# The stores of the experts' result tiles begun by ScalarE instead of SyncE, in a graph layer with a mixture of experts

## The chip, the cores and the metric

The kernel runs on one core of one Trainium2 chip. Its time is the device time of one execution in microseconds (us), as the median over the runs. The engines of the core are TensorE (PE), VectorE (DVE), ScalarE (ACT), GpSimd (POOL) and SyncE (SP), which only begins transfers. Each goes through its own list of instructions in order; they meet at semaphores.

## The reference

Two layers over 6250 nodes with 256 features (float32) and 106250 edges, sorted by destination. The first is a graph layer on the normalised rows, the second a feed-forward layer in which each row goes to 2 of 8 experts:

```python
h = xn @ W_eff.T                                  # W_eff: small weights set to 0
msg = edge_weight[:, None] * h[src]
mask0 = (norm(msg, axis=1) < 0.1 * mean_norm) & ~(locked[dst] | (src == dst))
x = x + segment_sum(where(mask0, 0, msg), dst) + b

xn = layernorm(layernorm(x)) * gamma + beta
top_vals, top_idx = top_k(xn @ Wr + br, 2);  w = softmax(top_vals)
for e in range(8):
    y_e = gelu(xn @ W1[e] + b1[e]) @ W2[e] + b2[e]    # 256 -> 512 -> 256
    y = y + y_e * w_full[..., e, None]
x = x + y
```

## The kernel before

The kernel has three blocks. The first two read the inputs, prune W, make a table of the edges' tiles and compute all rows of h, which go to memory. The third, from about 310 us on, does the rest, and all that follows is about it.

**Columns.** The nodes are 49 windows of 128; seven windows are a chunk, and there are seven chunks. The edges are 831 tiles of 128. A *column* is one pair of an edge tile and a window: 132 of them in a chunk, 924 in all (TOTAL). In each column ACT makes weights (`keep`, L1064), DVE a weighted one-hot from them (`hots`, L1356), and PE adds S times G into the sums of the chunk's windows (`add_up`, L1165), where G holds gathered rows of h. POOL gathers the rows by indirect transfers, eight edge tiles (a lot) at a time, into a ring of 40 tiles (`gather_lot`, L1005); a lot's place is free when PE has used it. When a lot is due DVE makes its coefficients (`lot`, L1336 to L1343), and ACT's keep waits for these. ACT's results stand in 11 slots and DVE's in 11 slots, so ACT can be 11 columns ahead of DVE, and DVE 11 ahead of PE. Every twelve columns each engine reads the next tile and window numbers into registers (L839).

**The end of a chunk.** Behind its last column DVE adds the sums to the chunk's rows (`evict`, L1364), takes statistics at column 3 of the following chunk (`stats`, L1369), ACT the root at 6 (`std`, L1070), then rows are normalised and routed; DVE chooses the experts at column 33 (`choose`) and assigns the places at 38 (`assign`, L1433), upon which POOL scatters the rows in the order of their experts (`scatter`, L1017).

**Tiles of the experts.** Each chunk gives 22 tiles of 128 rows for one expert each, 154 in all. Tile n of chunk c begins at column T, which is 54, 59, 64, ... columns behind the first column of the chunk that follows: `TURN_AT[n] = COL0[c + 1] + MOE_AT + PACE * (n - FIRST[c])`, with MOE_AT 54 and PACE 5. Its steps are bound to columns: SP loads the rows and the expert's W1 at T-8 (L951, L955), PE transposes at T (L1205), DVE scales at T+4 (L1456), PE computes the hidden values at T+6 (`into_hidden`, L1216), ACT the gelu at T+10 (`gelu`, L1101), PE the output at T+12 (`out_of_hidden`, L1229), DVE adds the bias into `yrow` at T+16 (`finish`, L1467, semaphore y_down), and SP stores that tile at T+17 (L960, semaphore y_out). yrow has two slots: finish of tile n+2 waits for the store of tile n. POOL's `gather_outputs` (L1030) waits for all stores of a chunk and fetches each node's two result rows, which DVE combines (`combine`, L1479). The last chunk's tiles come after column 924, when no more columns are summed.

**The order on an engine** is what its loop over g writes out: for each column g the steps whose number it is, one after another, waits included. On SP these are, per g, the store of a chunk's rows, the loads ahead, the loads of the tile at T-8 (each with waits for PE: turned4 and hid_up, three buffers), the store of the tile at T+17, and the transfers for the combine (L966, L976). On ACT they are keep(g), the root, normalisation and copies of the routing, the exponent, and gelu.

Of the kernel before, what the change touches and what calls it, by code (L numbers as in the profile page):

```python
# [12 lines left out]
P = 128  # L13
# [23 lines left out]
def gnn_moe_kernel(nc, x, src, dst, edge_weight, node_lock, W, b, gamma, beta, Wr, br, W1, b1, W2, b2, out):  # L37
# [38 lines left out]
    HID_AT, OUT_AT, LATE = PACE + 1, 2 * PACE + 2, 4  # L76
    MTILES = [2 * n + EXPERTS for n in SIZES]
    FIRST = [sum(MTILES[:c]) for c in range(CHUNKS + 1)]
    CHUNK_OF = [c for c in range(CHUNKS) for _ in range(MTILES[c])]
# [17 lines left out]
    ys_dram = [nc.dram_tensor(f"slot_outputs{c}", (MTILES[c] * P, D), F32).ap() for c in range(CHUNKS)]  # L97

    with ExitStack() as ctx:
# [623 lines left out]
        with ExitStack() as c2:  # L723
# [41 lines left out]
            yrow = sb2("yrow", [P, 2, D])  # L765
# [62 lines left out]
            y_out = [sem2(f"y_out{s}") for s in range(2)]  # L828
# [44 lines left out]
            def tiles_at(g, offset):  # L873
                return [n for n in range(FIRST[CHUNKS]) if TURN_AT[n] + offset == g]
# [8 lines left out]
            with nc.Block() as block:  # L883
                @block.sync
                def _(sp):
                    sp.wait_ge(tab_out, 16)
                    sp.dma_start(tab[0:1, :, :], tab_dram.rearrange("(a c) n -> a c n", a=1)).then_inc(tab_in, 16)
                    chunks = EXPERTS * HC
                    sp.dma_start(param_rows[0:chunks, :], b1.rearrange("e (c h) -> (e c) h", h=P)).then_inc(params_in, 16)
                    sp.dma_start(param_rows[chunks:chunks + KC, :], gamma.rearrange("(c k) -> c k", k=P)  # L890
                                 ).then_inc(params_in, 16)
                    sp.dma_start(param_rows[chunks + KC:RPAR, :], beta.rearrange("(c k) -> c k", k=P)
                                 ).then_inc(params_in, 16)
                    sp.dma_start(br_b[:, :], br.rearrange("(a d) -> a d", a=1).to_broadcast([P, EXPERTS])
                                 ).then_inc(params_in, 16)
                    sp.dma_start(Wr_sb[:, :, :], Wr.rearrange("(c k) e -> k c e", k=P)).then_inc(params_in, 16)

                    gen_chunks = sp.value_load(rounds_i[0:1, 0:1], min_val=1, max_val=GROUPS)
                    with sp.Fori(0, gen_chunks) as c:
                        sp.wait_ge(gen_ev, c + 1)  # L900
                        sp.dma_start(lockc[:, 0, 0:GROUP * P].rearrange("p (a w e) -> p a w e", a=1, e=P),
                                     lock_dram[bass.ds(c * GROUP, GROUP), :].rearrange("(a w) e -> a w e", a=1)
                                     .unsqueeze(0).to_broadcast([P, 1, GROUP, P])).then_inc(gen_lock, 16)
                    sp.wait_ge(gen_done, 1)
                    sp.dma_start(acc_dram.rearrange("(w p) d -> p w d", p=P), acc[:, 0:WINDOWS, :]).then_inc(rows_kept, 16)

                    def lock_row(c):
                        sp.dma_start(lockc[:, c % 2, 0:SIZES[c] * P],
                                     lock_dram[STARTS[c]:STARTS[c + 1], :].rearrange("(a w) e -> a (w e)", a=1)
                                     .to_broadcast([P, SIZES[c] * P])).then_inc(lock_in[c % 2], 16)  # L910

                    def rows_of(c):
                        return acc_dram[STARTS[c] * P:STARTS[c + 1] * P, :].rearrange("(w p) d -> p w d", p=P)

                    def load_rows(c):
                        sp.dma_start(xc[:, c % 2, 0:SIZES[c], :], rows_of(c)).then_inc(xc_in[c % 2], 16)

                    lock_row(0)
                    lock_row(1)
                    sp.wait_ge(rows_kept, 16)  # L920
                    load_rows(0)
                    load_rows(1)
                    sp.dma_start(w2_sb.rearrange("p (a d) -> p a d", d=D),
                                 W2.rearrange("e (c k) d -> k (e c) d", k=P)).then_inc(out_weights_in, 16)
                    sp.dma_start(b2_b[:, :, :].rearrange("p e d -> p (e d)"),
                                 b2.rearrange("(a e) d -> a (e d)", a=1).to_broadcast([P, EXPERTS * D])
                                 ).then_inc(out_weights_in, 16)
                    sp.wait_ge(zeros_set, 1)
                    for s in range(2):
                        sp.dma_start(xs_dram[s].rearrange("(t p) d -> p t d", p=P),  # L930
                                     xg[:, 0:1, :].to_broadcast([P, XBUF // P, D])).then_inc(zeroed, 16)

                    experts = []
                    for g in range(END):
                        for c in chunks_at(g, 1):
                            sp.wait_ge(evicted, c + 1)
                            sp.dma_start(rows_of(c), xc[:, c % 2, 0:SIZES[c], :]).then_inc(xc_out, 16)
                        for c in chunks_at(g, 26):
                            if c + 2 < CHUNKS:
                                lock_row(c + 2)  # L940
                                sp.wait_ge(normed, STARTS[c + 1])
                                sp.wait_ge(xc_out, 16 * (c + 1))
                                load_rows(c + 2)
                        for n in tiles_at(g, -8):
                            c = CHUNK_OF[n]
                            if n == FIRST[c]:
                                sp.wait_ge(sent, 32 * STARTS[c + 1])
                            if n >= XS:
                                sp.wait_ge(turned4, n - XS + 1)
                            row = (n - FIRST[c]) * P  # L950
                            sp.dma_start(xrow[:, n % XS, :], xs_dram[c % 2][row:row + P, :]).then_inc(x_in4[n % XS], 16)  # L951
                            expert = expert_of(sp, n, experts)
                            if n >= XS:
                                sp.wait_ge(hid_up, n - XS + 1)
                            sp.dma_start(w1_now[:, n % XS].rearrange("p c (a h) -> p c a h", a=1),  # L955
                                         W1.rearrange("e (c k) h -> k c e h", k=P)[:, :, bass.ds(expert, 1), :]
                                         ).then_inc(w1_in[n % XS], 16)
                        for n in tiles_at(g, OUT_AT + LATE + 1):
                            sp.wait_ge(y_down, n + 1)
                            sp.dma_start(ys_dram[CHUNK_OF[n]][(n - FIRST[CHUNK_OF[n]]) * P:(n - FIRST[CHUNK_OF[n]] + 1) * P, :], yrow[:, n % 2, :]).then_inc(y_out[n % 2], 16)  # L960
                        for c in range(CHUNKS):
                            if g == COMBINE_AT[c] - 8:
                                if c > 0:
                                    sp.wait_ge(stored, 16 * c)
                                sp.wait_ge(xc_out, 16 * (c + 1))
                                sp.dma_start(xo[:, 0:SIZES[c], :], rows_of(c)).then_inc(xo_in, 16)  # L966
                            if g == COMBINE_AT[c] + 40 and c < CHUNKS - 1:
                                sp.wait_ge(added, 2 * STARTS[c + 1])
                                sp.dma_start(out[STARTS[c] * P:STARTS[c + 1] * P, :].rearrange("(w p) d -> p w d", p=P),
                                             xo[:, 0:SIZES[c], :]).then_inc(stored, 16)  # L970
                    last = CHUNKS - 1
                    for j in range(SIZES[last]):
                        w = STARTS[last] + j
                        rows = P if w < WINDOWS - 1 else TAIL
                        sp.wait_ge(added, 2 * STARTS[last] + SIZES[last] + j + 1)
                        sp.dma_start(out[w * P:w * P + rows, :], xo[0:rows, j, :]).then_inc(stored, 16)  # L976
                    sp.wait_ge(stored, 16 * (last + SIZES[last]))
                    for s in range(2):
                        sp.wait_ge(y_out[s], 16 * (FIRST[CHUNKS] // 2))
                    sp.wait_ge(xc_out, 16 * CHUNKS)  # L980
# [68 lines left out]
                def _(act):  # L1049
# [55 lines left out]
                    for g in range(END):  # L1105
# [11 lines left out]
                            exps(c)  # L1117
                        for n in tiles_at(g, HID_AT + LATE):
                            gelu(n)

                @block.tensor
                def _(pe):
# [407 lines left out]
```

## Time and profile before

| | us |
|---|---|
| median of 3 runs | 1966.49 |
| lowest and highest | 1958.7, 1967.09 |
| the profiled execution | 1961.82 |
| its span in the trace | 1959.6 |
| TensorE busy in it | 1394.5 |
| VectorE, ScalarE, GpSimd busy | 931.6, 730.1, 1092.2 |

The span goes from the first to the last recorded instruction; the time beside it also holds what lies around them. The mean granted clock of TensorE was 0.846 of full speed. A busy time says how long an engine's instructions ran, not that anyone waited for them; what an engine was idle for stands in the waits.

### The profile page before, as it was taken

The page shows a single profiled execution, that of the slowest core. Times are in us where ns is not written, and L with a number is a line of the kernel's source. Part 1 is how long each engine was busy: PE and PEld are TensorE (multiplying, and loading weights), DVE is VectorE, ACT ScalarE, POOL GpSimd, SP SyncE. Part 2 cuts the span into 40 slices and gives each one's busy share as a digit, 9 for nine tenths or more (in the row PEclk, how much of TensorE's full clock was granted, in tenths as well). Part 3 has the DMA queues.
Part 4 walks back from the last instruction along what each step waited for, and adds up shares of the span by engine and source line. Part 5 has one row for each costly group of instructions (what it writes and reads, how often), then busy time and mean ns, then how long its engine had stood idle before and what let it go on. Part 6 is the DMA issues. An engine that isn't in the chain of part 4 may idle for free. (4 is left out here: it accounts for less than half of the span.)

```text
span 1959.6 us, 30368 instructions
## 1 busy us (share of the span) xinstructions
PE 1394.5 (71%) x7510; PEld 1188.1 (61%) x7517; DVE 931.6 (48%) x2874; ACT 730.1 (37%) x1984; POOL 1092.2 (56%) x1163
## 2 busy tenths in 40 slices
PE   2647972665639985778868877688857885889494
PEld 2546861444428874667747766577746774778483
DVE  7988872443334534445434444344434444444132
ACT  0643410333324543435433443344433452444121
POOL 2871004777567646766476746775577747730412
PEclk7778975777579988889969988789989997989697
DMA  5001116933437754667546664667456754654474
GB/s 165 1 1 38 56 50 239 357 105 106 131 126 215 220 171 132 200 180 220 150 163 211 208 187 139 202 208 227 143 175 216 229 157 148 211 161 140 164 251 133
DMA packets 195707, 320.14 MB, mean 163 GB/s; under 512 B 25552, under 2 KB 122049, under 8 KB 195426
## 3 DMA queue, kind: packets, MB, share of 16 engines
q1 hardware_dynamic: 146162, 183.03, 28.5%
q0 software_dynamic: 49392, 135.37, 23.3%
q8 instruction: 60, 0.98, 0.2%
q14 instruction: 93, 0.76, 0.1%
HBM read 253.25 MB, written 65.05 MB: 162 GB/s over the span
## 5 line engine op out<-in xcount | busy, mean ns | idle before, releaser
L1005 POOL DMA_INDIRECT big<-h_rows,scratch x831 | 795.8, 958 | 386.7 <-issue 239.5
L1165 PE MATMUL ps<-big 128*128 x1848 | 579.4, 441 | 362.6 <-DVE big L1356 362.4
L1165 PEld LDWEIGHTS ps<-big 128*128 128x128 f32 x1848 | 372.0, 220 | 463.9 <-issue 417.7
L1064 ACT ACTIVATE big<-scratch,coef 128x128 f32 x924 | 391.2, 488 | 659.3 <-DVE coef L1343 457.5
L1356 DVE SCALAR_TENSOR_TENSOR big<-nodes,coef,big 128x128 f32<-128x128 f32 x924 | 305.1, 349 | 488.6 <-ACT big L1064 403.1
L1216 PEld LDWEIGHTS ps<-xTt,big 128*128 128x128 f32 x2464 | 319.6, 204 | 12.2 <-issue 3.8
L1216 PE MATMUL ps<-xTt,big 128*128 128x128 f32 x2464 | 320.7, 287 | 2.9 <-ACT hidT L1101 2.9
L1229 PE MATMUL ps<-acc,hidT 128*128 x1232 | 303.3, 390 | 16.1 <-issue 8.1
L1229 PEld LDWEIGHTS ps<-acc,hidT 128*128 128x128 f32 x1232 | 237.5, 196 | 53.5 <-issue 20.7
L1101 ACT ACTIVATE hidT<-ps,param_cols 128x128 f32<-128x128 f32 x616 | 175.2, 366 | 211.2 <-PE ps L1216 207.4
L1017 POOL DMA_INDIRECT slot_inputs<-scratch,pos_slot x98 | 96.4, 984 | 148.6 <-DVE pos_slot L1433 120.9
L1030 POOL DMA_INDIRECT acc<-slot_outputs,pos_got x98 | 98.5, 1005 | 132.6 <-DMA slot_outputs<-yrow 59.9
L596 PE MATMUL ps<-partA,big 128*128 128x147 bf16 x832 | 121.1, 315 | 35.7 <-DVE partA L506 35.6
L1336 DVE COPY coef<-scratch 128x8 f32<-128x8 f32 x104 | 19.7, 189 | 251.7 <-DMA big<-h_rows,scratch 251.6
L596 PEld LDWEIGHTS ps<-partA,big 128*128 128x128 bf16 x832 | 97.6, 120 | 55.7 <-DVE partA L506 40.9
L1456 DVE TENSOR_SCALAR xTt<-ps,param_cols 128x128 f32<-128x128 f32 x308 | 111.4, 403 | 33.1 <-PE ps L1205 32.9
L1467 DVE TENSOR_TENSOR yrow<-ps,acc 128x256 f32<-128x256 f32 x154 | 64.8, 420 | 119.4 <-PE ps L1229 92.8
L1205 PE MATMUL ps<-ident,acc 128*128 128x128 f32 x308 | 64.4, 294 | 35.6 <-DMA acc<-slot_inputs 34.0
L1205 PEld LDWEIGHTS ps<-ident,acc 128*128 128x128 f32 x308 | 45.4, 152 | 55.4 <-DMA acc<-slot_inputs 36.6
L991 POOL COPY gen_idx<-scratch 128x2 int32 x1 | 0.6, 608 | 133.1 <-issue 133.1
L506 DVE TENSOR_TENSOR partA<-oneA,w_parts 128x2352 bf16<-128x2352 bf16 x52 | 72.7, 1398 | 0.0
L626 PE MATMUL ps<-WT,xT 128*128 128x256 f32 x196 | 49.1, 391 | 26.6 <-DVEq L559 26.6
(253 smaller groups left out, 1000.1 us busy)
## 6 DMA issues: line engine op xcount, KB each, us to landing
big<-in_L_ffn_W_dram SPq DMA_DIRECT2D x154, 512.0 KB, 4.1
acc<-slot_inputs SPq DMA_DIRECT2D x154, 128.0 KB
slot_outputs<-yrow SPq DMA_DIRECT2D x154, 128.0 KB
big<-h_rows,scratch POOLq DMA_INDIRECT x831
scratch<-rows SPq DMA_DIRECT2D x14, 896.0 KB, 7.2
h_rows<-scratch SPq DMA_DIRECT2D x7, 899.5 KB, 4.7
rows<-acc SPq DMA_DIRECT2D x1, 6272.0 KB, 25.3
rows<-scratch SPq DMA_DIRECT2D x7, 896.0 KB, 6.5
```

Source lines behind the costliest of these rows:

```text
L596: last = pe.matmul(ps[:, 5, 0:3 * WINDOWS], oneB[:, s, t // INNER, :, t % INNER], partA[:, s, t // INNER, :, :, t % INNER].rearrange("p a ...
L1005: nc.gpsimd.indirect_dma_start(G[:, t % RING, :], None, h_dram, bass.IndirectOffsetOnAxis(ap=src_rows[:, t, 0:1], axis=0)).then_inc(gather ...
L1017: nc.gpsimd.indirect_dma_start(xs_dram[c % 2], bass.IndirectOffsetOnAxis(ap=pos_slot[:, k, j:j + 1], axis=0), xg[:, j, :], None).then_inc( ...
L1030: nc.gpsimd.indirect_dma_start(y_got[:, j, :], None, ys_dram[c], bass.IndirectOffsetOnAxis(ap=pos_got[:, c, part, j:j + 1], axis=0)).then_ ...
L1064: act.activation(keepw[:, g % KEEP, :], lockc[:, c % 2, bass.ds(win * P, P)], ACT.Identity, scale=coef[:, 1, bass.ds(slot, 1)], bias=coef[ ...
L1101: last = act.activation(hidT[:, n % 2, k, :], ps[:, HID, k * P:(k + 1) * P], ACT.Gelu, bias=b1T[:, bass.ds(expert * HC + k, 1)])
L1165: pe.matmul(psf[:, bass.ds(win * D, D)], S[:, g % HOTS, :], G[:, bass.ds(slot, 1), 0:D].rearrange("p a d -> p (a d)"), start=False, stop=F ...
L1205: last = pe.transpose(ps[:, XT, k * P:(k + 1) * P], xrow[:, n % XS, k * P:(k + 1) * P], ident[:, :])
L1216: last = pe.matmul(ps[:, HID, h * P:(h + 1) * P], w1_now[:, n % XS, k, h * P:(h + 1) * P], xTt[:, n % 2, k, :], start=(k == 0), stop=(k == ...
L1229: last = pe.matmul(ps[:, Y, 0:D], hidT[:, n % 2, k, :], w2_sb[:, bass.ds(expert * (HC * D) + k * D, D)], start=(k == 0), stop=(k == HC - 1))
L1356: dve.scalar_tensor_tensor(S[:, g % HOTS, :], nodes[:, bass.ds(win * P, P)], coef[:, 2, bass.ds(slot, 1)], keepw[:, g % KEEP, :], ALU.is_e ...
L1456: last = dve.tensor_scalar(xTt[:, n % 2, k, :], ps[:, XT, k * P:(k + 1) * P], gamma_col[:, k:k + 1], beta_col[:, k:k + 1], ALU.mult, ALU.add)
```

## The change

The wait for y_down and the transfer from yrow leave SP's loop and stand at the end of ACT's loop, at the same column T+17, behind the keep of that column and behind a gelu if there is one. The data, the semaphores and their counts stay the same.

```diff
@@ SP's loop over g
-                        for n in tiles_at(g, OUT_AT + LATE + 1):
-                            sp.wait_ge(y_down, n + 1)
-                            sp.dma_start(ys_dram[CHUNK_OF[n]][(n - FIRST[CHUNK_OF[n]]) * P:(n - FIRST[CHUNK_OF[n]] + 1) * P, :], yrow[:, n % 2, :]).then_inc(y_out[n % 2], 16)
@@ ACT's loop over g
                         for n in tiles_at(g, HID_AT + LATE):
                             gelu(n)
+                        for n in tiles_at(g, OUT_AT + LATE + 1):
+                            act.wait_ge(y_down, n + 1)
+                            act.dma_start(ys_dram[CHUNK_OF[n]][(n - FIRST[CHUNK_OF[n]]) * P:(n - FIRST[CHUNK_OF[n]] + 1) * P, :], yrow[:, n % 2, :]).then_inc(y_out[n % 2], 16)
```

## Rows read from the trace of the kernel before

**Rows 1.** The page's engines: busy us (share of the span) xinstructions.

```profile
PE 1394.5 (71%) x7510; PEld 1188.1 (61%) x7517; DVE 931.6 (48%) x2874; ACT 730.1 (37%) x1984; POOL 1092.2 (56%) x1163
```

**Rows 2.** Windows: stretch, its us, busy us by engine, PE's clock, DMA share, GB/s.

```profile
600.00:1772.80 1172.80, 911.98 (x4964) 787.21 (x4968) 514.13 (x1905) 483.86 (x1316) 745.44 (x771) 0.90 0.60 186
```

**Rows 3.** Waits, whole span: who waited for whom: us in total, times, longest us.

```profile
ACT big L1064 <- DVE coef L1343: 457.5, 82, 25.6
...
DVE big L1356 <- ACT big L1064: 403.1, 272, 5.3
PE ps L1165 <- DVE big L1356: 362.4, 126, 25.1
DVE coef L1336 <- DMA big<-h_rows,scratch: 251.6, 43, 22.9
...
POOL big L1005 <- PE ps L1165: 125.8, 43, 12.3
```

**Rows 4.** Timeline of PE: start us, us, instructions [idle before them <- releaser], column 58.

```profile
1450.55 2.12 PE L1165 MATMUL ps<-big 128*128 x4 [9.92 <-DVE big L1356]
```

**Rows 5.** Waits of SP's own queue, whole span, in the columns of rows 3.

```profile
SPq L955 <- PE ps L1216: 749.4, 132, 16.9
SPq L960 <- DVE yrow L1467: 210.6, 36, 8.9
```

**Rows 6.** Line L960, the moved transfer: xcount: least/median/most ns, first and last start.

```profile
L960 SPq DMA_DIRECT2D slot_outputs<-yrow x154: 319/467/1401, 607.2 to 1932.4; - x154
```

**Rows 7.** Timeline of SP in the tail.

```profile
1858.07 0.47 SPq L960 DMA_DIRECT2D slot_outputs<-yrow  x1
1858.64 0.37 SPq L966 DMA_DIRECT2D scratch<-rows  x1
```

**Rows 8.** Timelines of ACT, DVE and PE, 650.5 to 659 us, tiles 8 and 9.

```profile
650.85 1.27 ACT L1064 ACTIVATE big<-scratch,coef 128x128 f32 x3
654.33 0.88 ACT L1064 ACTIVATE big<-scratch,coef 128x128 f32 x2 [2.21 <-DVE coef L1343]
...
652.02 0.42 DVE L1467 TENSOR_TENSOR yrow<-ps,acc 128x256 f32<-128x256 f32 x1
652.36 0.60 DVE L1356 SCALAR_TENSOR_TENSOR big<-nodes,coef,big 128x128 f32<-128x128 f32 x2
...
657.91 0.42 DVE L1467 TENSOR_TENSOR yrow<-ps,acc 128x256 f32<-128x256 f32 x1
...
657.58 1.46 PE L1165 MATMUL ps<-big 128*128 x6
```

**Rows 9.** Timelines of DVE, PE and ACT, 1352 to 1373 us, columns 0 to 12.

```profile
1357.95 0.39 DVE L1467 TENSOR_TENSOR yrow<-ps,acc 128x256 f32<-128x256 f32 x1
...
1365.08 0.69 PE L1165 MATMUL ps<-big 128*128 x2 [1.20 <-DVE big L1356]
...
1358.07 0.30 ACT L1070 ACTIVATE sd<-mv,eps 128x7 f32<-128x7 f32 x1 [7.79 <-DVE mv L1372]
1361.05 0.49 ACT L1064 ACTIVATE big<-scratch,coef 128x128 f32 x1 [2.68 <-DVE coef L1343]
1361.56 1.28 ACT L1101 ACT_TABLE_LOAD   x1
```

**Rows 10.** Timelines of DVE and POOL, 1402 to 1419 us, columns 33 to 39.

```profile
1407.32 0.41 DVE L1467 TENSOR_TENSOR yrow<-ps,acc 128x256 f32<-128x256 f32 x1
...
1412.73 0.17 DVE L1415 TENSOR_SCALAR totals_i<-ps 128x8 int32<-128x8 f32 x1 [1.95 <-PE ps L1194]
...
1415.96 1.00 POOL L1017 DMA_INDIRECT slot_inputs<-scratch,pos_slot  x1 [6.57 <-DVE pos_slot L1433]
```

**Rows 11.** Line L839 on ACT, reading numbers into registers, in the columns of rows 6.

```profile
L839 ACTq TENSOR_LOAD <-tab x77: 1478/1499/4837, 339.1 to 1753.7; - x77
...
L839 ACTq TENSOR_LOAD <-tile_expert x14: 1201/2392/2826, 593.4 to 1885.0; - x14
```

**Rows 12.** Timeline of PE in the middle of the first chunk's tiles.

```profile
667.59 0.69 PE L1165 MATMUL ps<-big 128*128 x2 [0.19 <-DVE big L1356]
```

## The prediction

> **What bounds the kernel now.** I read the page's engine line first, then the windows by stretch, the table of waits, the waits of SyncE's own queue, and last the timeline around single stores. No engine is full: the busiest, TensorE (PE), has 71% of the span, GpSimd (POOL) 56%, VectorE (DVE) 48%, ScalarE (ACT) 37% [rows 1]. In the stretch in which edges and expert tiles share the engines, 600 to 1772.8 us, PE is busy 912 of 1173 us (78%), ACT 484 (41%), DVE 514 (44%) [rows 2]. The reader is to see there that ACT has time to spare on average; whether it has it at the right moments is another matter. The waits say that the engines run as a chain within each column: PE waits 362 us for DVE's one-hot (L1356), DVE waits 403 us for ACT's weights (L1064), ACT 457 us for DVE's coefficients, these 252 us for gathered rows, and POOL 126 us for PE to free the ring [rows 3]. So two regimes alternate. For part of a chunk the gathers come too late and everybody waits for POOL; PE's 9.92 us of idle at column 58 of a chunk is one of these [rows 4]. For the rest the ring is full, POOL waits for PE, and a microsecond lost by PE is a microsecond of the whole.
>
> The line that is moved is one wait and one issue per expert tile, 154 times. On SyncE (SP) the wait for the tile's result (y_down) cost 211 us of that queue in 36 places, beside 749 us for the hidden matmuls [rows 5]: SP is a queue that waits anyway. The issue takes 0.32 to 1.40 us there, 0.47 in the median [rows 6].
>
> **What the change removes.** From SP 154 x 0.47 = 72 us of issuing, and the wait. SP's other waits stay, and the one for the hidden matmuls comes later than y_down in most tiles: in nearly all tiles with full PE the store is issued some 3.8 us after its row was ready, because it stands behind the load of weights that waits for PE. So what SP does next comes 0.5 us sooner at most. It shows on the path once: at the tail SP issues a store at 1858.07 (0.47 us) and behind it, at 1858.64, the load of the rows that the combine of the sixth chunk waits for [rows 7]. That gives back 0.5 us. For a store that now starts 3.8 us sooner nobody waits: its slot of yrow is wanted two tiles (some 12 us) later. The last store of all starts when DVE has its row, whoever issues it: nothing.
>
> **What it adds.** ACT gets, behind the keep of column T+17 (T is the tile's first column), a wait for DVE's finish, which stands in column T+16 behind that column's one-hot, and then an issue. Until now ACT could be up to eleven columns ahead of DVE; now it can't pass T+17 before DVE has done T+16. Queued behind it on ACT are the next keeps (DVE waits for them), a gelu (PE), the register loads for the next twelve columns, and once a chunk a table load, the square root, normalisation, exponent.
>
> A usual tile, from [rows 8]: ACT's three keeps at 650.85 are columns 242 to 244; the store of tile 8 belongs behind 243. DVE's finish ends at 652.02 + 0.42 = 652.44. With the change the keep of 244 starts at 652.44 + 0.05 + 0.47 + 0.1 = 653.1 instead of 651.6, 1.4 us later. DVE used it from 652.66 on; it would get it at 653.7, so DVE is late by 0.8 to 1.0 us. PE comes to that column in its group of 657.58, 4.6 us after DVE had it. So the delay is hidden by PE's own lag, and the neighbouring tiles show the same. It doesn't add up from tile to tile, as ACT idles before the gelu, which waits for PE. Cost nothing; with no such cover it would be 0.8 us x 122 tiles (those before column 924) = 98 us, which is the upper end of this term.
>
> Where is that cover missing? I went through PE's idle times that end with DVE's one-hot and lie between the last gather-bound place of one chunk and the next scatter.
> - *Column 4 to 8, where a chunk is evicted* [rows 9]. ACT had run ahead during DVE's eviction: it stood idle 7.79 us until 1358.07 with keeps of two further columns and a table load (1.28 us) done. DVE's finish ends at 1357.95 + 0.39 = 1358.34. With the change the two keeps (0.9) and the table load (1.28) come behind the store: 1358.9, 1359.9, 1361.2. The following keep goes from 1361.05 to some 1361.85, and behind the gelu's table load and gelu PE's idle of 1.20 us before 1365.08 grows by 0.8. Five boundaries: 4.0 us.
> - *Column 33 to 38, choosing the experts* [rows 10]. finish ends at 1407.73 behind the choice; keep 35 would start at 1408.3, and the register load for columns 36 on (1.50 us, [rows 11]), done long before, comes behind it, then two keeps, a gelu, and the keep of column 38 at about 1412.1. DVE then has the one-hot at 1413.0, and the placing, which starts now at 1412.73, waits 0.3 us. POOL waits for what it makes (6.57 us of idle before 1415.96), so it counts in full: 5 x 0.3 = 1.5 us.
> - *The middle of a chunk's tiles*, where ACT reads both tile numbers (2.39 us, [rows 11]) and columns: PE meets DVE there with an idle of 0.19 us at 667.59 [rows 12], and the 1 us of delay passes. I saw it this tight in the first chunk only: 1.0 us.
> - *Columns 44 to 50*, behind the last tile: DVE late by 0.8, but the gathers behind the scatter come only at column 54 to 59, with 9 to 19 us of idle [rows 4]. Hidden, unless POOL gets faster.
>
> Sum: 4.0 + 1.5 + 1.0 - 0.5 = +6.0 us. The profiled execution took 1961.8 us, so 1967.8 in its terms; the median of the runs shown is 4.7 us above it, so 1966.5 + 6.0 = 1972.5.
>
> No row shows a transfer issued by ACT. Below: it blocks nothing, and the keep follows at once; then a place above costs 0.8 - 0.47 = 0.3 us instead of 0.8, and the sum is about +2.5. Above: it always takes SP's longest, 1.40; each of the eleven places costs 0.9 more, +16. I take SP's median, the nearest row.
>
> The Trainium skill bears on this ("Perfetto Trace Analysis", section "DMA Instruction — HWDGE"): for a DMA the sequencer itself stays held from the wait to the end of the issue, while an ordinary ACT instruction waits in a queue and frees the sequencer for the next. By it the +6 stands, and if issuing ran beside the rest it would be the +2.5. SP's rows agree in that each issue starts only when the one before has ended (1858.07 + 0.47, then 1858.64).
>
> **Rivals.**
> *A, slower: the wait closes a loop longer than PE's tile.* From one y_down to the next there are now, in series, the issue and hand-over (0.6), three keeps (1.3), a gelu (1.0), a keep (0.4), one-hot and finish on DVE (0.85): 4.15 us; and on average a lot's coefficients, which stop ACT 2.21 us in the tile shown [rows 8], every 1.8 tiles (+1.1), and the reading of columns, 1.50 us every 2.4 tiles [rows 11] (+0.6, less what overlaps): about 6.1 us. PE's tile is 657.91 - 652.02 = 5.9 us [rows 8]. If the loop sets the pace it costs 0.25 us x 122 = 30 us, less the 4.6 us of cover that each chunk starts with, so 12 us or so over the +6: 1985 us. For it: DVE waits for ACT in 403 us of places. Against it: on average a tile takes 1172.8 / 122 = 9.6 us [rows 2], since gathers hold it up. It decides from the point at which the loop passes 5.9 us.
> *B, faster: transfers.* The store leaves SP's queue, where it stands behind 512 KB of weights, and starts when these don't run; if gathers landed 5% sooner, DVE's 252 us of waits for them [rows 3] would give 12 us: 1955. Against it: those waits follow POOL's pace of issuing, not the landing. The Trainium skill ("DMA: Bandwidth & Descriptors", section "Issuing engines are not separate DMA queues") says that transfers begun by any engine run on the same 16 DMA engines and interleave, so only issue time is saved; by that rule this would be nothing.
> *C, nothing:* the few tight places are made up for at the next gather-bound column: 1966.5.
>
> **How the numbers follow.** Forecast (a few microseconds slower) 0.36, A 0.31, B 0.10, C 0.23. Against no change this kernel's measurement can tell 0.5%, 9.8 us: below 1956.7 is faster, above 1976.3 slower. The forecast's own range is 1966 to 1981, so a tenth of its chance lies beyond: slower 0.31 + 0.04 = 0.35, faster 0.10 (B), the same 0.55. Range: from 1957 (C with the spread of the runs shown, which reach 8 us below the median, and part of B) to 1986 (A, and the dear issue).
>
> **What would show it.** Right: ACT's keep behind each store starts some 0.6 us after finish ends; the table load for the square root moves from some 8 us ahead of finish to behind it; PE's idle at column 8 grows by 0.8; PE's lag behind DVE in usual tiles falls from 4.6 to 3.6 us and stays; stores start 0.05 us after finish; SP's wait moves wholly to L955. Wrong, as A: DVE's waits for ACT grow by over 60 us and PE's for DVE by over 15, and the spacing of finishes rises above 6 us where it was 5.9. Wrong, as B: the waits for gathers fall. The forecast falls too if an issue on ACT is not within 0.3 to 0.6 us.

## The result and the profile after

The changed kernel takes 2002.57 us (median of four runs, 2001.37 to 2005.5) beside 1962.64 us for the kernel before on the same chip (1958.7 to 1967.09): a ratio of 1.0204, interval 1.019 to 1.0219. That is some 40 us slower, against a forecast of 6 us and a range that ended at 1986. The profiled execution took 2005.5 us, 43.7 more than the one of before (1961.8). A further five runs on another occasion gave 1.0202 (last experiment).

First the page of the changed kernel, its engines and the queues of the transfers (packets, MB, share of the 16 engines' time).

```profile
PE 1413.0 (71%) x7510; PEld 1191.6 (59%) x7517; DVE 941.0 (47%) x2874; ACT 738.0 (37%) x1984; POOL 1093.0 (55%) x1163
...
q1 hardware_dynamic: 123986, 162.84, 24.4%
q0 software_dynamic: 49392, 135.37, 23.1%
q10 hardware_dynamic: 22176, 20.19, 3.0%
```

The instruction counts are those of [rows 1]: nothing was added to the computation. Busy time grew by 18.5 us on PE, 9.4 on DVE, 7.9 on ACT and 0.8 on POOL, and no engine is nearer to being full. PE's 18.5 us for the same matmuls are a part of the 43.7 that I don't count as a cause: the clock granted over the whole span was 0.846 before and 0.843 after, and the second experiment below, which loses nothing, has 1404.2 us of busy PE at 0.840; how much of the 18.5 comes back in the time stays open. The 20 MB of the stores have a third queue, q10; queue and engine of the issue are really changed. So what was lost must be looked for in idle time, and the table of waits of the changed kernel has it (waiting engine and line, releaser: us in total, times, longest us; L1061 is the keep, L1064 before).

```profile
DVE big L1356 <- ACT big L1061: 472.1, 369, 6.3
...
ACT big L1061 <- DVE coef L1343: 399.2, 84, 24.5
PE ps L1165 <- DVE big L1356: 391.6, 157, 24.9
...
DVE coef L1336 <- DMA big<-h_rows,scratch: 236.8, 41, 21.8
...
ACT big L1061 <- DVE big L1356: 197.1, 88, 10.1
POOL big L1002 <- PE ps L1165: 153.1, 39, 15.9
```

Beside [rows 3] the reader is to see one chain. DVE waits for ACT 69.0 us longer (403.1 to 472.1) and in 97 more places; PE waits for DVE 29.2 us longer (362.4 to 391.6), in 31 more places; POOL waits for PE 27.3 us longer (125.8 to 153.1). At its source stands a row that was hardly there before: ACT's keeps held up by DVE, 197.1 us in 88 places (7.7 us in 6 before). That is the new wait, booked on the first work behind it; the row names DVE's one-hot as the releaser and not finish, which runs right behind it. The waits for gathered rows did not grow: 236.8 us, 14.8 fewer.

On SP's own queue the wait for y_down is gone and those for the hidden matmuls have taken it over: 851.3 us where [rows 5] had 749.4 and 210.6.

```profile
SPq L955 <- PE ps L1216: 851.3, 133, 17.1
```

### The profile page after: what moved, and what is told of

The parts are those of the page before. It is cut to its first block and busy times, and to the rows that moved or that the text cites. A ratio compares the mean times of both kernels' runs of the same rounds, so it can differ in the third digit from the quotient of the medians.

```text
span 2003.3 us, 30368 instructions
## 1 busy us (share of the span) xinstructions
PE 1413.0 (71%) x7510; PEld 1191.6 (59%) x7517; DVE 941.0 (47%) x2874; ACT 738.0 (37%) x1984; POOL 1093.0 (55%) x1163
## 5 line engine op out<-in xcount | busy, mean ns | idle before, releaser
L1165 PE MATMUL ps<-big 128*128 x1848 | 587.3, 442 | 392.5 <-DVE big L1356 391.6
L1061 ACT ACTIVATE big<-scratch,coef 128x128 f32 x924 | 401.5, 487 | 810.1 <-DVE coef L1343 399.2
L1165 PEld LDWEIGHTS ps<-big 128*128 128x128 f32 x1848 | 367.4, 219 | 506.8 <-issue 463.3
L1356 DVE SCALAR_TENSOR_TENSOR big<-nodes,coef,big 128x128 f32<-128x128 f32 x924 | 316.0, 350 | 552.5 <-ACT big L1061 472.1
L1216 PEld LDWEIGHTS ps<-xTt,big 128*128 128x128 f32 x2464 | 324.0, 206 | 15.0 <-issue 6.3
L1216 PE MATMUL ps<-xTt,big 128*128 128x128 f32 x2464 | 325.5, 289 | 5.1 <-ACT hidT L1098 5.1
L1229 PE MATMUL ps<-acc,hidT 128*128 x1232 | 308.7, 396 | 15.9 <-issue 7.1
L1229 PEld LDWEIGHTS ps<-acc,hidT 128*128 128x128 f32 x1232 | 241.8, 200 | 54.7 <-issue 20.1
L596 PE MATMUL ps<-partA,big 128*128 128x147 bf16 x832 | 121.4, 315 | 34.8 <-DVE partA L506 34.6
L1336 DVE COPY coef<-scratch 128x8 f32<-128x8 f32 x104 | 20.4, 196 | 237.0 <-DMA big<-h_rows,scratch 236.8
L1467 DVE TENSOR_TENSOR yrow<-ps,acc 128x256 f32<-128x256 f32 x154 | 64.6, 419 | 116.2 <-PE ps L1229 91.5
L1205 PE MATMUL ps<-ident,acc 128*128 128x128 f32 x308 | 63.9, 292 | 28.3 <-DMA acc<-slot_inputs 26.7
```

The costliest lines, as they stand in the source:

```text
L596: last = pe.matmul(ps[:, 5, 0:3 * WINDOWS], oneB[:, s, t // INNER, :, t % INNER], partA[:, s, t // INNER, :, :, t % INNER].rearrange("p a ...
L1061: act.activation(keepw[:, g % KEEP, :], lockc[:, c % 2, bass.ds(win * P, P)], ACT.Identity, scale=coef[:, 1, bass.ds(slot, 1)], bias=coef[ ...
L1165: pe.matmul(psf[:, bass.ds(win * D, D)], S[:, g % HOTS, :], G[:, bass.ds(slot, 1), 0:D].rearrange("p a d -> p (a d)"), start=False, stop=F ...
L1205: last = pe.transpose(ps[:, XT, k * P:(k + 1) * P], xrow[:, n % XS, k * P:(k + 1) * P], ident[:, :])
L1216: last = pe.matmul(ps[:, HID, h * P:(h + 1) * P], w1_now[:, n % XS, k, h * P:(h + 1) * P], xTt[:, n % 2, k, :], start=(k == 0), stop=(k == ...
L1229: last = pe.matmul(ps[:, Y, 0:D], hidT[:, n % 2, k, :], w2_sb[:, bass.ds(expert * (HC * D) + k * D, D)], start=(k == 0), stop=(k == HC - 1))
```

## Where the delay shows

ACT's and DVE's rows at a chunk's boundary, the counterpart of [rows 9], in the timelines of the changed kernel (start us, us, engine, line, operation, [idle before <- releaser]; L1119 is the store, L1467 finish, L1067 the square root).

```profile
1375.20 1.26 ACT L1061 ACTIVATE big<-scratch,coef 128x128 f32 x3 [4.65 <-issue]
...
1384.66 0.39 DVE L1467 TENSOR_TENSOR yrow<-ps,acc 128x256 f32<-128x256 f32 x1
...
1385.09 0.33 ACTq L1119 DMA_DIRECT2D slot_outputs<-yrow  x1
1385.66 0.88 ACT L1061 ACTIVATE big<-scratch,coef 128x128 f32 x2 [7.42 <-DVE big L1356]
1386.34 0.73 DVE L1356 SCALAR_TENSOR_TENSOR big<-nodes,coef,big 128x128 f32<-128x128 f32 x2 [1.02 <-ACT big L1061]
1386.56 1.28 ACT L1067 ACT_TABLE_LOAD   x1
1387.86 0.30 ACT L1067 ACTIVATE sd<-mv,eps 128x7 f32<-128x7 f32 x1
```

Finish ends at 1385.05, the issue starts 0.04 us later and takes 0.33, and the next keep starts 0.24 us behind it: 0.61 us behind finish in this place, 0.61 in the median of the tiles. Before, that keep started 0.60 us *ahead* of finish's end in the median. DVE then stands idle 1.02 us, and the table load, which used to be done before finish, comes behind it. All this is as forecast. ACT's idle time itself is no longer than before (7.42 us against 7.79 in [rows 9]); but before, two keeps and the table load were done ahead of it, and now they are still to do.

What was not forecast is what becomes of DVE's lost 1.1 us in a usual tile. The next two timelines are of the same place, columns 87 to 90 of the sixth chunk: first the kernel before, then the third experiment, in which these tiles' stores are ScalarE's (its L1366 is the one-hot, L1489 the combine of finished rows, L1175 PE's scatter-add).

```profile
1492.76 0.63 DVE L1356 SCALAR_TENSOR_TENSOR big<-nodes,coef,big 128x128 f32<-128x128 f32 x2
...
1493.94 2.85 DVE L1479 SCALAR_TENSOR_TENSOR scratch<-acc,weight,scratch 128x256 f32<-128x256 f32 x7
1496.71 0.61 DVE L1356 SCALAR_TENSOR_TENSOR big<-nodes,coef,big 128x128 f32<-128x128 f32 x2
...
1496.89 1.46 PE L1165 MATMUL ps<-big 128*128 x6
```

```profile
1508.08 0.33 ACTq L1129 DMA_DIRECT2D slot_outputs<-yrow  x1
1508.66 1.26 ACT L1069 ACTIVATE big<-scratch,coef 128x128 f32 x3 [1.09 <-DVE big L1366]
...
1509.33 0.74 DVE L1366 SCALAR_TENSOR_TENSOR big<-nodes,coef,big 128x128 f32<-128x128 f32 x2 [1.02 <-ACT big L1069]
...
1510.62 2.85 DVE L1489 SCALAR_TENSOR_TENSOR scratch<-acc,weight,scratch 128x256 f32<-128x256 f32 x7
1513.39 0.61 DVE L1366 SCALAR_TENSOR_TENSOR big<-nodes,coef,big 128x128 f32<-128x128 f32 x2
...
1512.36 1.03 PE L1175 MATMUL ps<-big 128*128 x4
1513.91 0.69 PE L1175 MATMUL ps<-big 128*128 x2 [0.52 <-DVE big L1366]
```

Before, the one-hots of columns 87 and 88 are done at 1493.39 and PE takes them from 1496.89, 3.5 us and more later: ample cover. With the store on ACT they come 1.1 us later relative to PE, and PE still doesn't wait for them. But DVE goes on 1.1 us late. It has 2.85 us of combining to do, and the one-hot of column 89, which was ready just in time before (one unbroken group of six matmuls, two for each of three columns), now comes too late: PE's group breaks behind four, with 0.52 us of idle. The delay was hidden where it arose and came out two columns on.

I went through the 121 tiles up to column 924 in the trace of the kernel before, taking PE's lag behind DVE (start of the scatter-add less end of the one-hot) by column, in the median:

| column | T+16 | T+17 | T+18 | T+19 | T+20 | T+21 | T+22 |
|---|---|---|---|---|---|---|---|
| lag, us | 1.11 | 1.87 | 3.26 | 2.68 | 1.63 | 1.08 | 1.87 |

The least lag over T+18 to T+22 is under 1.1 us (the delay) in 89 of the 121 tiles, under 0.3 in 68. After the change PE meets DVE (lag under 0.3 us, from column 200 on) in 166 columns instead of 122, and the median lag at T+19 is 1.88 us.

PE's delay against before thus grows all along a chunk, by 6 to 9 us in each from the third on: at the ends of the second to the seventh chunk it is 2.9, 12.2, 18.3, 26.7, 34.8 and 40.7 us. Summed over these six by column: 4 to 12 +11.4; 12 to 33 +5.9; 33 to 39 +5.3; 39 to 54 +6.4; 54 to 76 -6.6; 76 to 120 +17.3; the rest +0.6: together +40.3. Only the start of the gather-bound part gives anything back. The first chunk's columns cost nothing (0.4 us), as no tile is in work there yet: the first store stands at column 203. Up to that column both kernels do the same work, and yet the two traces lie up to 3.3 us apart, so a few us of each of these sums are noise. The second trace of the changed kernel (last experiment) has +11.5, -1.9, +5.5, +7.7, -7.9 and +17.2 in the same six stretches and 32.2 at the end: columns 12 to 33 are not settled, the others repeat.

## The experiments

Each was compared with runs of the kernel before on the same chip (median 1963.13 us in the first four, 1959.32 in the next four, 1961.61 in the last two).

**The wait without the store.** SP stores as before; ACT only waits where the change has it wait.

```diff
@@ ACT's loop (SP's loop is that of before)
+                        for n in tiles_at(g, OUT_AT + LATE + 1):
+                            act.wait_ge(y_down, n + 1)
```

> The kernel before (SP still stores), but ACT gets the same wait for y_down at column T+17, without any transfer. Theory L (the change costs what ACT's lost run-ahead costs: the keep of T+18 can't be made before finish of T+16 has ended): the wait alone delays that keep to 0.1 us behind finish, and DVE comes late by about 0.6 us per tile instead of the 1.1 us measured with wait and issue, so about half of the +40 us, 1975 to 1988 us. Rival I (the transfer's issue on ACT is what costs): the time of the kernel before, 1959 to 1967 us. Rival T (the stores' earlier transfers disturb others): also the time of before.

1993.59 us, ratio 1.0152 (1.0119 to 1.0184). Three quarters of the loss come with nothing issued on ACT at all. I had expected about half, from a delay of 0.6 us for each tile; in its trace the one-hot of T+18 starts 0.92 us behind finish in the median, where it was 0.18 before, so it is late by 0.74. Its waits:

```profile
DVE big L1358 <- ACT big L1064: 458.7, 360, 5.7
...
PE ps L1167 <- DVE big L1358: 384.2, 144, 24.6
...
ACT big L1064 <- DVE yrow L1469: 152.8, 74, 9.9
```

The third row is the wait itself: ACT held by finish for 152.8 us in 74 places.

**The store without the wait.** ACT stores, but five columns later (T+22), where finish is long done. As a tile has five columns, the issues stand at the columns where the changed kernel has them, each for the tile before.

```diff
-                        for n in tiles_at(g, OUT_AT + LATE + 1):
+                        for n in tiles_at(g, OUT_AT + LATE + 6):
```

> The changed kernel with ACT's wait and store five columns later, at T+22 instead of T+17, where finish (T+16) should be done when ACT arrives. The issue (0.33 us and 0.25 us to the next keep) remains, 154 times. Theory L: within 8 us of the kernel before, since the issues fall into ACT's idle time and ACT keeps some columns of run-ahead. Rival I: near the changed kernel, +30 to +40 us. Rival T: near the changed kernel too, since the stores are still begun by ACT on its own queue and not behind SP's load of weights.

1964.29 us, 1.0015 (0.9996 to 1.0034): the loss is gone, with the same 154 issues on the same engine and queue.

```profile
DVE big L1356 <- ACT big L1061: 401.5, 281, 5.6
PE ps L1165 <- DVE big L1356: 356.4, 125, 24.8
```

Both rows are back at [rows 3], and ACT's keeps are held by DVE for 10.7 us in 8 places, about as before the change (7.7 in 6). So neither the issue by itself nor the queue can be the cause.

This kernel can't decide on rival T, the earlier transfers, since its stores start later than those of the kernel before: 5.31 us behind finish in the median of the 121 tiles, where it was 2.95. Two others can. In the first kernel the stores start as before (2.96 us) and 1.52% is lost; in the kernel that stores at T+19, below, they start as early as in the changed kernel (0.03 us) and 0.52% is lost.

**The middle and the edges of a chunk.** Two kernels split the stores between ACT and SP: the first gives ACT the nine tiles per chunk that lie in the steady stretch (54 in all), the second all others (100).

```diff
@@ ACT's loop, and the complement in SP's loop
                         for n in tiles_at(g, OUT_AT + LATE + 1):
+                            if not (n % 22 < 9 and CHUNK_OF[n] < CHUNKS - 1):   # the edges: without "not"
+                                continue
                             act.wait_ge(y_down, n + 1)
```

> ACT stores at T+17 only the first nine tiles of chunks 0 to 5 (store columns 71 to 111 of a chunk, 54 of 154 tiles); SP stores the others as before. Theory L with the cover of the prediction (PE's lag of 4.6 us, or a gather that is late anyway, hides the delay of a usual tile): 0 to +6 us. Rival A of the prediction (each tile costs the same, as ACT, DVE and the store close a loop that is longer than PE's tile): 54/122 of 40 us, +15 to +20 us.

> The complement of e3_mid_on_act: ACT stores at T+17 the last thirteen tiles of each chunk (store columns 116 to 131 and 4 to 44) and all 22 tiles of the last chunk, SP the others. Theory L with cover: nearly all of the change's cost, +32 to +40 us. Rival A (the same cost for each tile): +20 to +25 us.

1979.44 us (1.0076, 1.0049 to 1.0102) and 1988.25 us (1.0126, 1.0092 to 1.016). The two add up to 2.02%, the whole. If usual tiles were covered, the first would have cost almost nothing; it cost 15 us, 0.28 us for each of its tiles; the 100 others cost 25 us, 0.25 each, with the 32 behind column 924 among them. The loss is spread over the middle and the edges and not bound to the few places that I had picked.

**One and two columns later.** ACT stores at T+18, and at T+19.

```diff
+                        for n in tiles_at(g, OUT_AT + LATE + 2):      # or + 3
```

> The changed kernel with ACT's wait and store one column later, at T+18, so that one more keep goes out ahead of the wait. Theory L (what costs is the time by which the keep behind the wait is late): one keep takes 0.39 us of ACT, so the keep behind the store is late by 0.7 us instead of 1.1, while the issue stays: +12 to +28 us over the kernel before, between e2_act_five_later and the changed kernel. Rival I (the issue costs): as the changed kernel, +40 us.

> The same at T+19, two more keeps ahead of the wait, so that finish has in most tiles ended when ACT arrives. Theory L: 0 to +12 us, near e2_act_five_later; what stays of a cost are the columns in which DVE's long blocks (statistics, choice, placing) stand ahead of finish. Rival W (any wait of ACT for DVE's finish couples the two engines, wherever it stands): still over +20 us.

1985.18 us (1.0136, 1.0114 to 1.0159) and 1970.26 us (1.0052, 1.0035 to 1.007). With the changed kernel and the second experiment: 2.04, 1.36, 0.52 and 0.15% at T+17, 18, 19 and 22. Each column that ACT may be ahead is worth some 13 to 16 us at first. Both lie where theory L had them, though one premise of the second was wrong: finish has not ended in most tiles when ACT arrives, as 65 of 122 stores still start within 0.1 us of its end. ACT's keeps still wait for DVE at T+19, but for 69.7 us instead of 197.1, and DVE's waits for ACT are back where they were:

```profile
DVE big L1356 <- ACT big L1061: 404.5, 267, 5.3
...
ACT big L1061 <- DVE big L1356: 69.7, 56, 4.2
```

**Finish first.** DVE does finish at the front of column T+16, ahead of the column's one-hot instead of behind it; the store is ACT's in the first kernel and SP's in the second.

```diff
@@ DVE's loop
+                        for n in tiles_at(g, OUT_AT + LATE):
+                            finish(n)
...
-                        for n in tiles_at(g, OUT_AT + LATE):
-                            finish(n)
```

> The changed kernel with DVE's finish as the first step of column T+16, ahead of that column's one-hot and of the blocks of statistics, choice and placing. Theory L: y_down comes 0.35 us sooner in a usual tile and 3 to 4 us sooner in the block columns, so a good third of the +40 us goes: +15 to +30 us, unless DVE then waits for PE's output matmuls. Rival (DVE's finish early makes DVE wait for PE, which lags): +40 us or more.

> The kernel before (SP stores) with the same move of finish to the front of column T+16. It tells what the move does by itself: theory L expects 0 within 8 us, since nobody but SP waits for y_down and PE's wait for it (L1229) is 7 us in all; a gain would mean that PE's lag had been cut by DVE's blocks; a loss that DVE waits for PE's output.

1988.72 us (1.0137, 1.0112 to 1.0163) and 1984.69 us (1.0122, 1.0098 to 1.0145). The move itself, which I had taken for nearly free, costs 1.22%. The waits of the second show why:

```profile
DVE big L1356 <- ACT big L1064: 294.2, 215, 5.8
DVE yrow L1467 <- PE ps L1229: 261.9, 108, 7.2
```

At the front of the column finish meets PE's output matmuls before they end: DVE waits for them in 108 places, and its one-hot behind it. With finish there, the store on ACT at T+17 adds 0.15% only (1.0137 against 1.0122, and their intervals overlap). In the second kernel the keep of T+18 starts 0.80 us behind finish already, with no wait on ACT, so there is little run-ahead left for the wait to take. That fits the account, but the pair doesn't prove it: its base is another kernel, slower by 1.22% and with waits of its own.

**Wait and store apart.** ACT waits at T+17 and issues at T+22; beside it the changed kernel once more.

```diff
                         for n in tiles_at(g, OUT_AT + LATE + 1):
                             act.wait_ge(y_down, n + 1)
+                        for n in tiles_at(g, OUT_AT + LATE + 6):
+                            act.wait_ge(y_down, n + 1)
                             act.dma_start(...)
```

> ScalarE waits for y_down at column T+17, as in the changed kernel, but begins the store only at T+22. The wait alone cost 1.52%, the store alone (at T+22) 0.15%, both at T+17 2.04%. If the two costs simply add and the 2.04 is the noise of single medians, this takes 1.67% or more, up to 2.04: ratio 1.016 to 1.021. If the surplus comes from the issue standing in series behind the wait, where it makes the next keep another 0.37 us later just where TensorE's lag is used up, taking it out of there gives 1.012 to 1.018, near the wait alone; ScalarE's keep of T+18 then starts some 0.25 us after finish's end instead of 0.61.

> The changed kernel once more beside it, on the same chip: 1.019 to 1.022 as before. It is the run that the other is compared with.

2015.24 us (1.028, 1.0263 to 1.0298) and 1998.88 us (1.0202, 1.0182 to 1.0222). Neither expectation for the first holds, and the fault is in the experiment's design: T+22 of one tile is T+17 of the next, so each issue stands right behind the next tile's wait, still in series; the keep of T+18 starts 0.61 us behind finish, as in the changed kernel, and not the 0.25 expected. And it now stores a tile late, after a wait for the next tile's finish. As yrow has two slots, DVE's finish then waits for stores, which in the second experiment came to 6.1 us only:

```profile
DVE yrow L1469 <- DMA slot_outputs<-yrow: 46.2, 15, 4.9
```

It doesn't separate what it was meant to: why the whole (2.04%) is more than the wait (1.52%) and the issue (0.15%) together; see below.

## Why the prediction was wrong

*Right, and shown:* that the wait would tie ACT to DVE; the store starts 0.03 us after finish (forecast 0.05) and the keep 0.61 (0.6); the one-hot is late by 1.1 us per tile (0.8 to 1.0); the table load of the square root moves behind finish; at the boundary that was read, PE's idle before column 8 grew from 1.20 to 1.92 us (forecast 0.8 more); SP's waiting goes to L955; an issue on ACT takes 0.326 us (within 0.3 to 0.6). In the tail SP issues the load of rows right behind the weights, at 1901.04, with no store between, as forecast; whether that gave the 0.5 us can't be read, since PE's delay grows by another 3.0 us behind column 924.

*Wrong:* the term of the usual tile, costed at nothing. The step that failed is "PE comes to that column 4.6 us after DVE had it. So the delay is hidden". It compares the delay with the lag at one column, of one tile. The 4.6 us is above the median of that column (3.26), and the delayed engine keeps its delay until it next has idle time to lose it in; three columns on, at T+21, the lag is 1.08. PE's lag was to fall by 1 us and stay so; it fell from 3.26 to 2.68 us at T+18 and from 1.08 to 0.40 at T+21, and PE's delay did add up from tile to tile, by 17.3 us over columns 76 to 120 of six chunks. The condition that was noted, that the neighbouring tiles show the same, looked at more tiles but at the same column. The no-cover bound, 98 us, stood in the working; the truth, 40.7 us by PE at the end of the last chunk, lies between it and nothing, and it was taken at the wrong end.

*Wrong in size:* columns 4 to 8 were to cost 4.0 us, and columns 4 to 12 cost 11.4; columns 33 to 38 were to cost 1.5, and cost 5.3. The 0.8 us of the one boundary that was read was taken for all five; at those of the third and fourth chunk PE had no idle time before column 8, and got 1.92 and 1.93 us.

*The rivals.* A, the loop longer than PE's tile, has nearly all its signs: DVE's waits for ACT grew by 69.0 us (over 60 asked), PE's for DVE by 29.2 (over 15), and it priced the usual tile at 0.25 us x 122 = 30 us; the middle tiles measured 0.28 each, and 40.7 us over 122 tiles is 0.33. But that it came so near is luck in part. Its own terms, 4.15 + 1.1 + 0.6, make 5.85 us and not 6.1, which is below PE's 5.9, so by them the loop would cost nothing. Its 1985 was too low because it credited 4.6 us of cover to each chunk (taking 18 us off, which is four chunks' worth), and that cover is what isn't there: 30 + 6 = 36 without it. The mean spacing of finishes within a chunk grew from 7.98 to 8.38 us, in the tiles up to column 924 (the forecast's 5.9 was one tile's). That a closed loop of the summed length sets the pace is not shown, however: PE is held by DVE in 44 more columns, which is not in every tile. What is shown is that the loss needs a wait that holds ACT (first and second experiment), falls with each column of run-ahead given back (fifth and sixth), and lies in all parts of the chunk (third and fourth). B falls: the waits for gathers did fall, by 14.8 us, but the time went the other way; that they fell because everything else is later, so that gathers have more time, is my reading and not shown. The Trainium skill's rule that transfers begun by any engine run on the same 16 DMA engines ("DMA: Bandwidth & Descriptors", section "Issuing engines are not separate DMA queues") fits the second experiment, where a queue of its own for the stores gave 1.0015. C falls: gather-bound columns gave back 6.6 us of some 47.

*The surplus* of 0.4% over wait and issue. At T+22 the issue delays nothing: the one-hot of T+18 starts 0.18 us behind finish, as before the change. Behind the wait it adds to the delay: the keep starts 0.61 us after finish where the wait alone has 0.24, and the one-hot is late by 1.10 us instead of 0.74. So the wait alone makes 67% of the delay and 75% of the loss. The surplus then asks for no cause of its own, and not for a loss that grows faster than the delay: an issue costs where it stands behind the wait and adds to the delay. This is read from the traces; the ninth kernel, which was to test it, didn't. And the interval of the first experiment, 1.0119 to 1.0184, leaves the size of the surplus uncertain.

None of these kernels beats the one before. The store at T+22 on ACT is as fast within what can be measured (1.0015).

## What to carry to other kernels

A store that is moved to a compute engine costs little by its issue and much by the wait ahead of it, if that engine runs ahead of the one it waits for: what is given up is the run-ahead. So put it where its producer has long finished (here five columns later: 2.04% became 0.15%), not at the same place in the order as on a queue that waits anyway. And when a delay is called hidden, follow it past the column in which it arises, to the next idle time of the delayed engine, and take the least cover on that way, in many tiles and not in one.

## What the runs showed of the hardware

An issue on ACT's queue took 0.325 to 0.344 us in all 154 cases, in the source view of the changed kernel (least/median/most ns), where the same transfer on SP took 319/467/1401 [rows 6].

```profile
L1119 ACTq DMA_DIRECT2D slot_outputs<-yrow x154: 325/326/344, 604.6 to 1976.1; - x154
```

The keep that follows in ACT's list never starts earlier than 0.25 us behind the issue's end, in 122 of 122 tiles. This agrees with the Trainium skill ("Perfetto Trace Analysis", section "DMA Instruction — HWDGE"), by which the sequencer is held from the wait to the end of the issue. It was the dearer of the two readings weighed in the forecast, and still a small one.

The engine itself need not stand still. Activations that stand ahead of the issue in the list and haven't run yet can start while it runs. In the second experiment some did during 116 of the 154 issues, as here at 657.63; in the changed kernel, where the wait for finish lets them all run out first, during 5.

```profile
656.61 1.14 ACT L1098 ACTIVATE hidT<-ps,param_cols 128x128 f32<-128x128 f32 x4 [0.81 <-PE ps L1216]
657.46 0.33 ACTq L1119 DMA_DIRECT2D slot_outputs<-yrow  x1
657.63 2.03 ACT L1061 ACTIVATE big<-scratch,coef 128x128 f32 x5
```

So the issues took 50 us of ACT's queue in all (154 x 0.326), and the kernel lost 0.15%, which can't be told from nothing; held by the wait, ACT lost 153 us, and the kernel 1.52%.
